# Cross attention: the first half of every probability tile from the sixth on is added on VectorE

## The edit

`on_vector(tile)` says for which tiles VectorE adds the first half of the columns. Before, it held for odd `t` from 5 on in the first three groups and for every `t` from 5 on in the last. Now it holds for every `t` from 5 on in all groups.

```diff
     g, t = divmod(tile, KT)
-    return t > 4 and (t % 2 == 1 or g + 1 == KV)
+    return t > 4
```

## The computation

```python
x = x + _L0_xattn_ref(_layernorm(x), ctx_1024, ...)     # the part that the change touches
    scores = jnp.einsum('bhqd,bhkd->bhqk', q, k) / scale   # 16 heads, 4 KV heads, head size 64
    attn = jax.nn.softmax(scores, axis=-1)                 # sum over 4096 keys
    out = jnp.einsum('bhqk,bhkd->bhqd', attn, v)
x = x + _L0_attn_ref(_layernorm(x), ...)
x = x + _L0_ffn_ref(_layernorm(x), ...)
```

## The kernel as it stood

| | |
|---|---|
| time, median of 3 runs | 582.07 us (581.57 to 585.79) |
| profiled execution | 587.33 us |
| its span, first to last instruction | 585.5 us |
| mean granted TensorE clock | 0.911 of full speed |
| busy: TensorE | 541.7 us (93%) |
| busy: GpSimd | 336.9 us (58%) |
| busy: VectorE | 353.1 us (60%) |
| busy: ScalarE | 280.7 us (48%) |

### One profiled run, no edit

The page is one execution under the profiler, slowest core; times in us unless marked ns, Lnnn a source line. Parts: engine busy times, 40 slices in busy tenths (PEclk is TensorE's granted clock), DMA queues, the critical chain, the costliest instruction groups (busy, mean ns, idle before and its releaser), DMA issues.

```text
span 585.5 us, 6942 instructions
## 1 busy us (share of the span) xinstructions
PE 541.7 (93%) x2496; PEld 338.8 (58%) x2496; DVE 353.1 (60%) x543; ACT 280.7 (48%) x486; POOL 336.9 (58%) x227
## 2 busy tenths in 40 slices
PE   4999999999989999999999999994939999699997
PEld 3777774545545554545445456543715554489997
DVE  3488865667657777557777153334396656425886
ACT  2868643524577453776635455440235644123552
POOL 2433618775878988689987876563992000301441
PEclk9999999999999999999999999996855555769999
DMA  6222020000000000000022600009100000000000
GB/s 197 73 72 73 1 81 8 0 2 0 0 1 2 0 0 2 0 1 1 2 80 81 270 1 0 2 7 361 64 0 0 1 1 0 1 0 1 2 1 19
DMA packets 11642, 20.59 MB, mean 35 GB/s; under 512 B 1110, under 2 KB 7896, under 8 KB 11224
## 3 DMA queue, kind: packets, MB, share of 16 engines
q1 hardware_dynamic: 11608, 20.15, 9.8%
HBM read 19.88 MB, written 0.26 MB: 34 GB/s over the span
## 4 chain that ended last, share of the span: by engine, by line
PE 84%; DVE 9%; ACT 3%; DMA 1%; issue 1%; POOL 0%; SPq 0%; ACTq 0%; DVEq 0%
PE ACC L1073 18%; PE S L1062 10%; PE S L1063 10%; PE S L1217 5%; PE ACC L1259 5%; PE MX L966 5%; PE MX L981 4%; PE S L1004 4%; DVE mpart L723 3%; PE S L1016 3%; PE MX L1186 3%; PE S L1166 2%; PE S L1150 2%; PE MX L1177 2%; PE S L935 2%; DMA wq_sb<-wq_dram 1%
## 5 line engine op out<-in xcount | busy, mean ns | idle before, releaser
L407 POOL TENSOR_TENSOR sum_p<-sum_p,probs 128x512 f32<-128x512 f32 (+1 forms) x124 | 220.2, 1776 | 55.6 <-ACT probs L565 40.0
L565 ACT ACTIVATE probs<-S 128x1024 f32<-128x1024 f32 x128 | 126.2, 1026 | 131.0 <-PE S L1063 128.7
L723 DVE TENSOR_REDUCE mpart<-MX 128x2 f32<-128x1024 f32 x112 | 136.9, 1223 | 74.6 <-PE MX L966 45.2
L1073 PE MATMUL ACC<-probs,V 128*64 128x512 f32 x512 | 123.5, 604 | 0.0
L1062 PE MATMUL S<-Q,K 128*128 128x512 f32 x256 | 104.0, 406 | 3.0 <-ACT Q L474 2.5
L1063 PE MATMUL S<-Q,K 65*128 65x512 f32 x256 | 101.4, 396 | 0.0
L768 DVE TENSOR_TENSOR ACC<-ACC,probs 128x512 f32<-128x512 f32 x65 | 45.2, 696 | 37.1 <-ACT probs L565 37.0
L1062 PEld LDWEIGHTS S<-Q,K 128*128 128x128 f32 x256 | 48.4, 189 | 27.1 <-issue 5.7
L1073 PEld LDWEIGHTS ACC<-probs,V 128*64 128x64 f32 x512 | 31.2, 136 | 54.0 <-issue 41.8
L468 POOL TENSOR_TENSOR w2hl<-w_sb,w2hl 128x256 fp32r<-128x256 f32 x32 | 23.7, 742 | 62.1 <-ACT w2hl L474 62.1
L1063 PEld LDWEIGHTS S<-Q,K 65*128 65x128 f32 x256 | 48.6, 190 | 9.0
(11 more groups left out here) (208 smaller groups left out, 957.3 us busy)
## 6 DMA issues: line engine op xcount, KB each, us to landing
w_sb<-w_dram SPq DMA_DIRECT2D x2, 4096.0 KB, 13.2
raw<-ctxT_dram SPq DMA_DIRECT2D x8, 512.0 KB, 3.2
sw_sb<-sw_dram SPq DMA_DIRECT2D x2, 1024.0 KB, 13.4
wq_sb<-wq_dram SPq DMA_DIRECT2D x1, 1024.0 KB, 7.5
wo_sb<-wo_dram SPq DMA_DIRECT2D x1, 1024.0 KB, 5.0
awk_sb<-awk_dram SPq DMA_DIRECT2D x2, 512.0 KB, 5.0
awq_sb<-awq_dram SPq DMA_DIRECT2D x1, 512.0 KB, 3.7
xs<-x_dram SPq DMA_DIRECT2D x1, 256.0 KB, 2.7
```

The costliest lines, as they stand in the source:

```text
L407: nc.gpsimd.tensor_tensor(total[:, cols], total[:, cols], probs[:, T % RING, cols], op=ALU.add).then_inc(psum_added, 1)
L565: nc.scalar.activation(probs[:, T % RING], S[T % 2].rearrange("p u q -> p (u q)"), ACT.Exp, scale=XSCALE).then_inc(probs_ready, 1)
L723: nc.vector.tensor_reduce(mpart[:, c, 2 * u:2 * u + 2], src[:], AX.X, ALU.max).then_inc(mx_reduced, 1)
L1073: last = mm(ACC[HD * b:HD * b + HD, 0, :], V[:, t, g * HD:g * HD + HD], probs[:, T % RING, b * 512:b * 512 + 512], start=(t == 0), stop=(t ...
```

## On the chip

New time over old: 1.028, so slower.

The kernel became slower: 599.83 us median (594.84 to 602.7) against 582.11 us, a ratio of 1.028 (95% interval 1.019 to 1.037). The profiled execution took 601.86 us, its span is 600.0 us, against 585.5 us before. So two traces explain 14.5 us. Executions differ by several microseconds behind the cross attention, whatever the kernel: between the two residual adds the trace of before has 101.0 us, and another kernel with the same code in that stretch had 97.5 us; the granted clock there differs too (0.50 and 0.59 in the first 10 us). The 14.5 us are taken from two traces that agree there (101.0 and 100.8 us).

What follows compares the result with a forecast made beforehand. TensorE was taken to bound the kernel where the change acts; its stalls of 2.9 us per group, 9 us over three groups, added to 582 us gave 591 us, range 584.5 to 598.

Steps and rivals of the forecast that it cites:

- GpSimd's relief counts nothing: Cross attention, first three head groups: GpSimd sheds about 44 us, none on the path, since the exponentials do not wait for it.
- TensorE stalls on the fourth fill: First three groups: later reduce 2 stalls TensorE 0.45 us in each of three four-fill blocks, 0.6 in two five-fill blocks.
- The other estimate: VectorE's extra adds, first three groups: if dependent adds follow only every 0.94 us, the loss becomes 15 us.
- The last block costs 0.3 us a group: Last block of each of three groups: about 0.3 us lost, as the maximum over the keys follows reduce 2.
- slower by over 1%: Whole kernel: chance 0.73, against 0.23 for within 1% and 0.04 for faster by over 1%.

## Afterwards

### Why the prediction was wrong

The main cause of the slowdown is the place of the extra adds in VectorE's queue. In the first three groups they hold back a reduction that TensorE's next fill of the shared buffer `MX` needs (a fill is a set of scores for the next group's maximum, which VectorE reduces). This costs 10.0 of the 14.7 us that were lost in the attention stretch, the time from VectorE's first copy of a row of maxima to its first reciprocal behind the last group. The other 4.8 us are lost at the heads of the second and third group, where TensorE begins a group's scores: there the extra adds of the last block hold back a copy on ScalarE. With all 39 adds kept, but no reduction behind more than two adds outside the last block of a group, the 10 us were gone (attention stretch 318.8 us, with the change 328.7, before 314.0); with the tiles 28 and 30 of each of the first three groups also given back to GpSimd it was 313.9 us, and the kernel took 0.9975 of the time of before (0.994 to 1.001).

- **GpSimd's relief counts nothing**: right. It shed 43 us, and narrowing GpSimd alone, without the adds on VectorE, gave 582.43 us beside 582.13 us.
- **TensorE stalls on the fourth fill, 7.7 of the forecast 9 us**: right in mechanism, too small in size. With the last block of each group left as before, the attention stretch was 9.98 us longer than before. The two terms were 0.45 us for a block of four fills and 0.6 us for one of five; the trace has blocks longer by 0.56 us (9.47 to 10.03) and by 0.72 us (10.84 to 11.56), and the last block of four in a group, where VectorE also makes two pieces of `Q` ahead of the second reduction, by 0.79 us (9.45 to 10.24). The adds were taken to follow each other every 0.7 us, and they do so every 0.80 us, since each waits until the one before is done.
- **The other estimate, 15 us if dependent adds follow each other every 0.94 us as in the last group**: a misreading. The adds of the last group that are 0.94 us apart (340.27 and 341.21 us in the trace of before) are so because the second waits 0.24 us for its probabilities from ScalarE. That 15 us lies close to the traced 14.5 us is luck.
- **The last block costs 0.3 us a group because the maximum over the keys follows the third reduction**: this step failed; it had the wrong path, and in place of its 0.9 us 4.75 us were lost. From the first copy of a row of maxima to the second, which has the first group's maximum in it, it took 82.73 us with the change and 82.74 with the last block left as before: that path lost nothing. The path that did lose was another one, through ScalarE. Its queue has the copy of VectorE's sum (`sum_v`) ahead of the copy of the row of maxima; the sum ended late, `sum_v` waited 2.62 us in place of 1.58, and TensorE's wait at the heads of the second and third group rose from 1.31 and 1.18 us to 2.33 and 2.20 us. That is 2.0 us. At the head of the fourth group the sum was as late (2.61 us in place of 1.57), but no copies of `Q` and `K` stand between the two there, and TensorE lost nothing.
- **The clock was left out**: behind each of these two longer waits TensorE's granted clock fell to 0.50 for a few microseconds, and the two heads took 1.3 and 1.4 us longer from their first score on, which with the 2.0 us makes the 4.75 us. With the last block of each group left as before the two waits were 2.5 us in sum again, as before the change, and the clock stayed at 1.00 there, although all stalls on fills were still there.
- **Range and chances**: slower by over 1% was the likeliest case, and it came. The time of 599.8 us lies 1.8 us above the range. The two traces differ by 14.5 us in their spans, which the measured terms above (10.0 and 4.75 us) cover; on top of the 582.1 us of before that would be 596.6 us, inside the range. The medians differ by 17.7 us, for the traced execution of before took 5.2 us more than its median, and that of the change 2.0 us more. The remaining 3 us were not traced. Granted clocks of 0.902 to 0.919 go with 602.7 to 594.8 us, and the runs of before went from 580.7 us at 0.919 to 585.7 us at 0.911, so the clock that a run was granted can make up such a difference; in which stretch it did is open.

What stays open is why two waits of 2.2 to 2.3 us are answered with the lower clock and waits of 1.2 to 1.3 us are not; no run varied the length of the wait alone. Moving the copy of the row of maxima ahead of the other copies on ScalarE was not tried.

### What to carry to other kernels

Work given to a half-idle engine costs what it delays, not what it takes: 39 adds of 0.69 us on an engine that was 60% busy cost 14.7 us in one order, and 33 of them nothing measurable in another. Before moving work, find for each instruction behind the new place who waits for it, and place the work in the gaps where the engine itself waits. Follow the end of a stage through every queue that it passes, for a copy that waits for the late result also holds what stands behind it.

### What the runs showed of the hardware

Adds on VectorE that each go into the PSUM tile written by the one before, and wait by a semaphore for it, start every 0.80 us, at 0.69 us each, while a reduction starts 0.61 us after an add that it does not depend on (209.49 to 210.10 us in the trace of before).

TensorE's granted clock fell to 0.50 (1.2 GHz) in the middle of a dense stage after a wait of 2.2 to 2.3 us, in two places, and not at once in the second: at the third group's head the first score started at 255.12, the starts were still 0.23 us apart up to 256.88, and 0.43 us apart from 258.10 on. In the 15 us before that wait of 2.20 us the engine's longest wait was 0.71 us. The page "TensorE: Matmul & The Clock Gate" of the Trainium skill (section "What's actually happening") has the gate follow how busy TensorE has lately been, between 1.2 and 2.4 GHz; the granted clock of 0.50 and 1.00 here agrees with these two levels.
